# Two scan directions with tokens on partitions, reordered through DRAM; 37 pair tiles in place of 39

### What is the reference?

```python
# layer 0: p = 3x3 mean of the normalised x, as (n, l, c); wm = weight * mask
t = jnp.einsum('nlc,ocd->nlod', p, wm)
y = jnp.einsum('nlod,nld->nlo', t, p) + bias
# layer 1: E = 192 channels, 16 states, 4 directions
xf = xi.reshape(Bs, E, L)                               # order (h, w)
xt = jnp.swapaxes(xi, 2, 3).reshape(Bs, E, L)           # order (w, h)
xs = jnp.stack([xf, xf[..., ::-1], xt, xt[..., ::-1]], axis=1)
...
h = phi * jnp.cumsum(dbx / (phi + 1e-12), axis=3)
y = jnp.einsum('bkdln,bknl->bkdl', h, c) + Ds[None, :, :, None]
y1 = y[:, 0]
y2 = y[:, 1, :, ::-1]
y3 = jnp.swapaxes(y[:, 2].reshape(Bs, E, Ws, Hs), 2, 3).reshape(Bs, E, L)
y4 = jnp.swapaxes(y[:, 3, :, ::-1].reshape(Bs, E, Ws, Hs), 2, 3).reshape(Bs, E, L)
ys = (y1 + y2 + y3 + y4)                                # then a layer norm over E
```

### What does the change do?

Directions 2 and 3 now use the second half's form: tokens on partitions, three products per chunk. ScalarE copies each chunk to SBUF and stores it to DRAM at the rows of its (h, w) places; when all eight stores have landed, two loads bring it back, and VectorE adds it to each chunk of directions 0 and 1 on the way out of PSUM. Between the halves stands a new part, "turn", with rates of its own for the work beside it. Of the pair tiles, the three last (one per group of 32 channels, with half of their pairs unused) become one tile of 96 pairs.

```diff
-DIAG = [... for t in range(5)] for j in range(3)]
+DIAG = [... for t in range(4)] for j in range(3)]
+LAST = [(p, p // Q * Q + (p + Q // 2) % Q) for p in range(C)]
...
-L23_BESIDE = {..., "wh": 0.8, "nat": 0.8, ...}
-L0_BESIDE = {..., "wh": 0.4, "nat": 0.4, ...}
+L23_BESIDE = {..., "wh": 0.8, "turn": 2, "nat": 0.8, ...}
+L0_BESIDE = {..., "wh": 0.3, "turn": 3, "nat": 0.4, ...}
...
 # TensorE
-                for c in range(NCH):
-                    gram(c + 1)
-                    ...
-                    for dst, e in ((pb[:, o:o + CH], slice(0, 128)), (pb[0:EB, o + 256:o + 256 + CH], slice(128, E))):
-                        for b in range(2):
-                            mm(dst, VT[:, NCH + c, b, e], g[:, b, :], start=(b == 0), stop=False)
-                        last = mm(dst, HS[64:128, c, e], chunk(T_c[64:128, :], c), start=False, stop=True)
...
-                    mm(y, g[:, 0, :], VT[:, c, 0, :], start=True, stop=False)
-                    mm(y[:, 0:128], chunk(y34[0], c), KC["k_id"][:, :], start=False, stop=False, skip_group_check=True)
-                    mm(y[:, 128:E], chunk(y34[1], c), KC["k_id"][0:EB, 0:EB], start=False, stop=False, skip_group_check=True)
-                    mm(y, chunk(T_c[0:64, :], c), HS[0:64, c, :], start=False, stop=False)
-                    mm(y, g[:, 1, :], VT[:, c, 1, :], start=False, stop=True).then_inc(ev["w_y"], 1)
+                for q in range(TURNS):
+                    turn, c = 1 - q // NCH, q % NCH
+                    ...
+                    if q >= 2:
+                        done = q - 1
+                        pe.wait_ge(ev["w_o"], s * NCH + min(done, NCH))
+                        if done > NCH:
+                            pe.wait_ge(ev["n_o"], s * NCH + done - NCH)
+                    ...
+                    mm(y, g[:, 0, :], VT[:, turn * NCH + c, 0, :], start=True, stop=False)
+                    mm(y, chunk(T_c[d, :], c), HS[d, c, :], start=False, stop=False)
+                    mm(y, g[:, 1, :], VT[:, turn * NCH + c, 1, :], start=False, stop=True).then_inc(ev["w_y"], 1)
+                    yield "wh" if turn else "nat"
+                    if q == NCH - 1:
+                        yield "turn"
 # ScalarE
+                def store(c):
+                    act.wait_ge(ev["w_o"], s * NCH + c + 1)
+                    to = y_dram.rearrange("(h w) e -> w h e", w=HW)
+                    act.dma_start(to[4 * c:4 * c + 4, :, :], Y34[:, c, :]).then_inc(ev["y_out"], 16)
                 for c in range(NCH):
+                    act.wait_ge(ev["w_y"], s * TURNS + c + 1)
+                    fn(Y34[:, c, :], pb[:, c % 2 * HL:c % 2 * HL + E], ACT.Copy).then_inc(ev["w_o"], 1)
+                    if c:
+                        store(c - 1)
                     yield "wh"
+                store(NCH - 1)
+                yield "turn"
+                act.wait_ge(ev["y_out"], (s + 1) * NCH * 16)
+                for h in range(2):
+                    part = y_dram[h * HL:(h + 1) * HL, :].rearrange("(c p) e -> p c e", p=CH)
+                    act.dma_start(Y34n[:, 4 * h:4 * h + 4, :], part).then_inc(ev["y_in"], 16)
+                yield from parts("nat", NCH)
 # VectorE
+                def natural(c):
+                    dve.wait_ge(ev["w_y"], s * TURNS + NCH + c + 1)
+                    if c % 4 == 0:
+                        dve.wait_ge(ev["y_in"], s * 32 + 32)
+                    o = c % 2 * HL
+                    v.tensor_tensor(YS[:, c, :], pb[:, o:o + E], Y34n[:, c, :], add).then_inc(ev["n_o"], 1)
                 for q in range(1, TURNS):
                     masked(q)
+                    if q > NCH + 1:
+                        natural(q - NCH - 2)
                     yield "wh" if q <= NCH else "nat"
+                    if q == NCH:
+                        yield "turn"
+                natural(NCH - 2)
+                natural(NCH - 1)
                 yield "nat"
```

More of the change, by code:

```diff
@@ L40 @@
 OFF2 = [[(p // 2, 2 * Q + 2 * t + p % 2) for p in range(128)] for t in range(16)]
-DIAG = [[[(Q * j + p // 4, Q * j + (p // 4 + 4 * t + p % 4) % Q) for p in range(128)] for t in range(5)] for j in range(3)]
+DIAG = [[[(Q * j + p // 4, Q * j + (p // 4 + 4 * t + p % 4) % Q) for p in range(128)] for t in range(4)] for j in range(3)]
+LAST = [(p, p // Q * Q + (p + Q // 2) % Q) for p in range(C)]
 PAIRS = [(OFF01[t], 0) for t in range(8)] + [(OFF2[t], 3) for t in range(16)] \
-    + [(DIAG[j][t], j) for j in range(3) for t in range(5)]
+    + [(DIAG[j][t], j) for j in range(3) for t in range(4)] + [(LAST, 4)]
 NPAIR = len(PAIRS)
@@ L47 @@
 NPC = 3
-PCOLS = NPAIR * C // NPC
+PIECE = [0, 13, 25, NPAIR]
 def pair_index():
@@ L97 @@
  inproj in_copied conv xi_sig xi_done x_wh proj tb_nat tb_wh tc_sb
- d_tr d_xb d_mm d_ex d_v ds_sum ds_red flag h_mm h_hs w_g w_gm w_y w_o n_o
+ d_tr d_xb d_mm d_ex d_v ds_sum ds_red flag h_mm h_hs w_g w_gm w_y w_o n_o y_out y_in
  s_mm s_abs s_x s_exp s_u s_t s_dv s_sel s_bc s_act s_step s_acc s_ys s_tr s_out s_own
@@ L113, with hybrid_kernel @@
 PREPARE = 12
-L23_BESIDE = {"in": 3, "conv": 1, "convb": 0.5, "proj": 1.7, "dt": 1, "hs": 1, "wh": 0.8, "nat": 0.8, "ln": 0, "c1": 0, "c2": 0, "se": 0}
-L0_BESIDE = {"in": 0, "conv": 0.6, "convb": 0.6, "proj": 0, "dt": 0.3, "hs": 0.3, "wh": 0.4, "nat": 0.4, "ln": 0.5, "c1": 1, "c2": 0.75, "se": 0}
+L23_BESIDE = {"in": 3, "conv": 1, "convb": 0.5, "proj": 1.7, "dt": 1, "hs": 1, "wh": 0.8, "turn": 2, "nat": 0.8, "ln": 0, "c1": 0, "c2": 0, "se": 0}
+L0_BESIDE = {"in": 0, "conv": 0.6, "convb": 0.6, "proj": 0, "dt": 0.3, "hs": 0.3, "wh": 0.3, "turn": 3, "nat": 0.4, "ln": 0.5, "c1": 1, "c2": 0.75, "se": 0}
 SETUP = 16 * (len([n for n, _, _ in WEIGHTS if not n.startswith("pair")]) + len(CONSTS) - 1)
-def hybrid_kernel(nc, x_dram, out_dram, pool_dram, w, k):
+def hybrid_kernel(nc, x_dram, out_dram, pool_dram, y_dram, w, k):
     with ExitStack() as ctx:
@@ L228, in hybrid_kernel @@
         DLT = rows(18.5, 1.5).rearrange("p (i d e) -> p i d e", i=4, d=2)
-        y34 = [rows(20), rows(21, 1, EB)]
+        Y34, Y34n = (rows(i, 1.5).rearrange("p (c e) -> p c e", c=NCH) for i in (20, 21.5))
         YS = rows(23, 1.5).rearrange("p (c e) -> p c e", c=NCH)
@@ L247, in pair_part @@
         def pair_part(buf, i):
-            return buf[:, i * PCOLS:(i + 1) * PCOLS]
+            return buf[:, PIECE[i] * C:PIECE[i + 1] * C]
         def dcol(i, rows=128):
@@ L351, in spread @@
                         src = pool_rows(4 * Q + 2 * (n - 8), [0, 2 * Q], [L, 2])
-                    else:
-                        src = pool_rows(2 * Q * ((n - 24) // 5) + 4 * ((n - 24) % 5), [L, Q], [L, 4])
-                    sp.dma_start(slot(m), src).then_inc(ev[f"ring{m % NRING}"], 16)
+                    elif n < 36:
+                        src = pool_rows(2 * Q * ((n - 24) // 4) + 4 * ((n - 24) % 4), [L, Q], [L, 4])
+                    else:
+                        src = pool_rows(Q // 2, [2 * Q * L, 3], [L, Q])
+                    sp.dma_start(slot(m, len(PAIRS[n][0])), src).then_inc(ev[f"ring{m % NRING}"], 16)
             spread(0)
@@ L385, in layer0 @@
                     n = s * NPAIR + t
-                    if s == 0 and t % (NPAIR // NPC) == 0:
-                        pe.wait_ge(ev["wsym"], t // (NPAIR // NPC) + 1)
+                    if s == 0 and t in PIECE:
+                        pe.wait_ge(ev["wsym"], PIECE.index(t) + 1)
                     pe.wait_ge(ev["pair_pp"], n + 1)
                     for h, cs in halves:
-                        last = mm(px[0:C, cs], wsym[:, t * C:(t + 1) * C], slot(n)[:, cs],
+                        k = len(PAIRS[t][0])
+                        last = mm(px[0:C, cs], wsym[0:k, t * C:(t + 1) * C], slot(n)[0:k, cs],
                                   start=(t == 0), stop=(t == NPAIR - 1), skip_group_check=True)
@@ L484, in layer1_in @@
                 pe.wait_ge(ev["ds_red"], s + 1)
-                for c in range(NCH):
-                    gram(c + 1)
-                    if c >= 4:
-                        pe.wait_ge(ev["w_o"], s * 4 + c // 2 - 1)
-                    g, o = GM[:, c % 4, :, :], c // 2 % 2 * HL + c % 2 * CH
-                    for dst, e in ((pb[:, o:o + CH], slice(0, 128)), (pb[0:EB, o + 256:o + 256 + CH], slice(128, E))):
-                        for b in range(2):
-                            mm(dst, VT[:, NCH + c, b, e], g[:, b, :], start=(b == 0), stop=False)
-                        last = mm(dst, HS[64:128, c, e], chunk(T_c[64:128, :], c), start=False, stop=True)
-                    last.then_inc(ev["w_y"], 1)
-                    yield "wh"
@@ L498, in layer1_in @@
-                for c in range(NCH):
-                    q = NCH + c
-                    if c + 1 < NCH:
+                for q in range(TURNS):
+                    turn, c = 1 - q // NCH, q % NCH
+                    d = slice(64 * turn, 64 * turn + 64)
+                    if q + 1 < TURNS:
                         gram(q + 1)
                     else:
[L503 to L509, removed]
```

(32 more changed lines are left out.)

### What does the profiler show before the change?

One profiled execution on the slowest core, in us unless ns is written; L12 is line 12 of the kernel. 1 busy time (PEld: TensorE's weight loads), 2 busy tenths in 40 slices (PEclk: granted clock), 3 DMA queues, 4 the chain that ended last, 5 costly groups with the idle time before them and its releaser, 6 DMA issues.

```text
span 1297.0 us, 9350 instructions
## 1 busy us (share of the span) xinstructions
PE 883.1 (68%) x3243; PEld 440.6 (34%) x3243; DVE 692.9 (53%) x1207; ACT 336.1 (26%) x824; POOL 121.0 (9%) x99
## 2 busy tenths in 40 slices
PE   0087727898975449798985349798975368975455
PEld 0022303354323215254323215264323134652233
DVE  7066585024794763335794763334793752238543
ACT  0000023411103325421103325421103346212233
POOL 3000003201000015001000015001000013010000
PEclk9997967999995669799996668799996578597655
DMA  7575505212440052112450052122440000000000
GB/s 301 154 264 171 181 24 179 81 64 71 147 158 12 1 170 65 49 62 82 142 167 13 0 171 65 49 66 91 144 151 0 0 1 1 1 15 0 0 1 12
DMA packets 32190, 107.81 MB, mean 83 GB/s; under 512 B 5560, under 2 KB 6656, under 8 KB 32128
## 3 DMA queue, kind: packets, MB, share of 16 engines
q1 hardware_dynamic: 31680, 105.49, 24.9%
q10 hardware_dynamic: 448, 1.57, 0.4%
HBM read 102.33 MB, written 4.72 MB: 83 GB/s over the span
## 4 chain that ended last, share of the span: by engine, by line
PE 50%; DVE 30%; ACT 8%; issue 5%; SPq 4%; DMA 3%; POOL 0%; DVEq 0%; ACTq 0%; POOLq 0%
PE px L390 14%; DVE arena L1052 11%; DVE ring L1034 4%; PE pb L450 3%; PE pb L493 3%; DMA ring<-pool_dram 3%; SPq L308 2%; PE pa L479 2%; PE pb L494 2%; PE pc L591 2%; PE pc L616 2%; ACT arena L785 1%; PE pa L413 1%; DVE ln L992 1%; PE pb L413 1%
## 5 line engine op out<-in xcount | busy, mean ns | idle before, releaser
L390 PE MATMUL px<-ring,wsym 128*96 128x512 f32 x624 | 314.2, 644 | 123.1 <-DVE ring L1034 122.9
L1034 DVE TENSOR_TENSOR ring<-rep,ring 128x1024 f32<-128x1024 f32 x156 | 194.2, 1256 | 70.0 <-DMA ring<-pool_dram 68.1
L390 PEld LDWEIGHTS px<-ring,wsym 128*96 128x96 f32 x624 | 102.5, 173 | 299.2 <-issue 194.2
L1052 DVE SCALAR_TENSOR_TENSOR arena<-arena,cols 128x1024 f32<-128x1024 f32 (+1 forms) x160 | 187.9, 1174 | 3.2
L1092 DVE TENSOR_TENSOR arena<-pa,k_tri 128x256 f32<-128x256 f32 x64 | 27.2, 424 | 168.4 <-PE pa L479 168.4
L1371 POOL TENSOR_TENSOR arena<-arena 128x384 f32<-128x384 f32 x64 | 71.7, 1129 | 129.2 <-ACT arena L775 129.2
L450 PE MATMUL pb<-w_dt,arena 128*128 128x384 f32 x128 | 59.5, 548 | 0.0
L572 PE MATMUL pa<-arena,w_c 128*96 128x512 f32 x48 | 33.5, 836 | 35.5 <-ACT arena L851 35.5
L851 ACT ACTIVATE arena<-arena,derived 128x1024 f32<-128x1024 f32 x12 | 14.9, 1240 | 158.5 <-DVE arena L1052 158.5
L493 PE MATMUL pb<-arena 128*128 128x128 f32 (+1 forms) x256 | 50.1, 325 | 0.0
L626 PE MATMUL pc<-k_id,XN 128*96 128x128 f32 x64 | 22.5, 425 | 40.5 <-ACT XN L722 40.2
(11 more groups left out here) (228 smaller groups left out, 1285.0 us busy)
## 6 DMA issues: line engine op xcount, KB each, us to landing
ring<-pool_dram SPq DMA_DIRECT2D x156, 512.0 KB, 4.3
rep<-pool_dram SPq DMA_DIRECT2D x12, 512.0 KB, 5.1
pool_dram<-pooled SPq DMA_DIRECT2D x24, 128.0 KB, 2.4
rep<-pool_dram SPq DMA_DIRECT2D x8, 256.0 KB, 8.4
wsym<-pair_w_dram SPq DMA_DIRECT2D x3, 624.0 KB, 10.0
arena<-pair_m_dram SPq DMA_DIRECT2D x3, 624.0 KB, 10.1
arena<-pair_wt_dram SPq DMA_DIRECT2D x3, 624.0 KB, 11.2
arena<-pair_mt_dram SPq DMA_DIRECT2D x3, 624.0 KB, 12.5
```

The costliest lines, as they stand in the source:

```text
L390: last = mm(px[0:C, cs], wsym[:, t * C:(t + 1) * C], slot(n)[:, cs], start=(t == 0), stop=(t == NPAIR - 1), skip_group_check=True)
L1034: v.tensor_tensor(slot(n), row(rep, PAIRS[t][1]), slot(n), mul).then_inc(ev["pair_pp"], 1)
L1052: ins = v.scalar_tensor_tensor(img(acc), src, w, img(acc), mul, add)
```

### How long did it take before?

| | |
|---|---|
| time, median of 3 runs | 1288.6 us (1279.11 to 1289.98) |
| profiled execution: its own time, span | 1298.74 us, 1297.0 us |
| busy share: TensorE, VectorE, ScalarE, GpSimd | 68%, 53%, 26%, 9% |
| mean granted TensorE clock | 0.814 |
| sample 1's scan, 547 to 604 us: TensorE busy, granted clock | 54.02 us of 57, 1.00 |
| the stretch behind it, 604 to 644 us: TensorE, VectorE busy | 32.20 us, 30.15 us of 40 |

### What was expected?

TensorE was taken to set the pace in the state-space turns. Matmuls -37, pair tiles -11, moved-in tiles +3, open DRAM trip +8, lower clock +6 sum to -31 us, so 1258 us; range 1242 to 1275 us.

### Faster or slower?

Change in run time: +0.7%.

| | before | changed |
|---|---|---|
| time, median of 20 runs | 1291.18 us | 1302.97 us |
| profiled execution: its own time, span | 1298.74 us, 1297.0 us | 1303.45 us, 1301.6 us |
| mean granted TensorE clock over the span | 0.814 | 0.786 |

The ratio is 1.007, with a 95% interval of 1.0037 to 1.0104: slower by 0.7% (by the medians 11.8 us), where 31 us less (2.4%) was forecast. The runs of the changed kernel fall in two groups, seven of 1287 to 1292 us with a mean granted clock of 0.790 to 0.795, and thirteen of 1300 to 1313 us at 0.773 to 0.792 (the profiled execution is of the second), and all ratios here leave out the slowest runs of each kernel, so that they can differ from the ratio of two medians by some tenths of a per cent.

What follows compares the result with a forecast made beforehand.

Steps and rivals of the forecast that it cites:

- TensorE as the bound: State-space turns: TensorE busy nearly always at full clock; dropping two identity matmuls saves 0.58 us per chunk, 37 us in all.
- VectorE's eight added adds run beside TensorE: Second half of each scan: VectorE's eight added additions run beside TensorE; the sum gives them no term.
- Sample 3's clock: The forecast's only clock term: lower clock after the stalls around the DRAM round trip, 6 us, an estimate.
- The trip through DRAM: Between the halves: copy, store, wait, load take 9 to 10 us; some 1 us open in samples 0 to 2, 5 in sample 3.
- The dropped pair tiles: Two tiles fewer: 1.72 us each in sample 0's first layer, 1.26 us each in later convolutions, 11 us saved.
- The way to a slower kernel that the forecast named: Small-row transfers take 15 us or more, TensorE stalls 6 us per turn, then half clock: near 1320 us; slower by over 1%: 0.05.

### Why was the prediction wrong?

The forecast was 31 us faster; the change made the kernel 0.7% slower (ratio 1.007, 1.0037 to 1.0104). **The main cause: what TensorE's shorter products saved in the four scans of layer 1 (28 us at the full clock) was more than paid back in the same scans, which became 20.2 us longer (about 10 of it six pair tiles that moved in), while the rest of the program became 15.6 us shorter. The largest payment is VectorE's branch at the end of each scan, which came out from beside the matmuls: 2.6 to 3.3 us in each of four samples, 12 us in all. The next is the clock of sample 3's scan, which has no pair tiles beside it: in the traced execution it ran nearly all of its 67.7 us at the 1.2 GHz level (granted clock 0.52), which cost an estimated 25 us there, against 14 us in the traced execution of the kernel before.** Eight dense tile products put between that scan's chunks in both kernels lifted the clock to 0.94 and 0.97 and made the kernels level (1296.69 and 1296.64 us). With the branch also put ahead of the last two additions the changed kernel took 1289.66 us, 7.0 us less than both, though in another series; in the traces its four scans took 10.4 us less than with the added products alone.

Point by point:

- **TensorE as the bound: right, but the saving was mis-sized.** The forecast took the two identity products, which added the stored sum of directions 2 and 3, at 0.58 us of a chunk's 2.43. A chunk fell from 2.42 to 1.98 us, 0.44, since the product over 64 rows that took 0.38 us behind an identity product takes 0.52 now. That is 28 us in 64 chunks instead of 37.
- **"VectorE's eight added adds run beside TensorE": this step failed.** These additions bring the stored sum to each chunk of directions 0 and 1. The last addition of each sample waits for the last chunk product, and VectorE, which works in order, can read its flag and branch only behind it. From the last product to the layer norm's statistics it took 1.3, 1.6, 1.2 and 1.1 us before and 4.6, 4.2, 4.2 and 4.3 us after the change. With the branch put ahead of the last two additions it took 2.1, 1.7, 2.4 and 0.3 us. The forecast counted the additions' length and not what stands behind them in VectorE's program. The other additions are not free either: they stand ahead of pair tiles in VectorE's order, and TensorE's waits for these tiles in sample 1 rose from 1.1 to 3.6 us (1.6 of them behind the last product).
- **Sample 3's clock: failed.** The forecast gave 6 us to low clock after waits in the turn, the new part between the halves. The clock fell two to three microseconds into the scan, long before the turn, and stayed: from 1136 to 1166 us TensorE was busy 27.42 us of 30 and the granted clock was 0.50, the 1.2 GHz level, with the new chunk products alone. With pair-tile products between them, in samples 1 and 2, it was 0.97. The Trainium skill (TensorE: Matmul & The Clock Gate, the part on the HAM clock gate) says that the default state is throttled "and activity releases the throttle". Here an engine busy nearly all the time was not released for 30 us, so the measurement decides.
- **That the change makes this clock lower is not shown.** When the clock falls differs between executions of scans with the same products. The old products ran at the low level from 1107 to 1137 us and then at the full clock in the kernel before, but at the full clock first and low from 1124 us to the end in the old kernel with 37 tiles (0.71). The new products fell at once in two traces (0.52) and only some 20 us into the scan in a third, that with the branch put ahead (0.71, 50.8 us). In the three traces without added products that fell at once TensorE had waited 1.0 us for ScalarE at the scan's start, in the two others 0.6 us; that wait lies ahead of the rewritten part, and its effect on the clock was not tested. So the 11 us between 25 and 14 are the difference of two executions, and part of them may be luck.
- **The trip through DRAM: in part.** The forecast put it at 9 to 10 us, of which 1 us would stay open in each of samples 0 to 2 and 5 us in sample 3. In sample 0 it took 13.8 us. Without the stores and loads the scan became 5.1 us shorter in sample 0 and 0.4 to 0.5 us shorter in samples 1 and 3; the whole kernel's ratio was 1.0021 (0.9985 to 1.0057) instead of 1.007. Why sample 0 differs is not shown: its two loads took 7.4 us to land (median) beside ring loads, in samples 1 and 2, also beside ring loads, 4.3 and 3.8, and in sample 3, which has none, 3.5. The Trainium skill (Trainium Kernel Development and Optimization, Key Constraints) says that queues of different engines run on the same 16 DMA engines and interleave; the landing times agree with it, but do not single it out.
- **The dropped pair tiles: seen in traces, not in the times.** The forecast took 11 us for them. The old kernel with 37 tiles and nothing else changed took 1290.58 us beside 1292.48, ratio 1.0036 (0.9989 to 1.0084). In its trace the three stretches between scans were 1.2 to 4.6 us shorter than in the kernel before, 8.9 us in all (7.5 forecast), but the first layer of sample 0, where 3.4 us were forecast, was not, and its scans, at other clocks, were 1.2 us longer.
- **The way to a slower kernel that the forecast named** (TensorE waits for the trip, then half clock for the second half) did happen, but in sample 0 only, 2.75 us of waiting and one tile at 3.62 us; it is a small part of the loss.

What stays open: what lets the clock of sample 3's scan fall and rise. Added dense products lift it; nothing else was tried. And with the clock held up and the branch ahead, the change gains 7.0 us where its matmuls are 28 us shorter. Sample 0's trip takes 5 us of that; two tiles more in each of three scans, at 1.72 us on TensorE against 1.25 us on VectorE later, about 3; the longer waits for tiles (about 1 us ahead of the last product in each of samples 1 and 2), a granted clock of 0.97 for 1.00 in samples 1 and 2 (an estimated 1.6 us each, 3% of some 54) and the wait of 2.3 us in sample 3's turn, some 7 more. These are estimates from single traces, and no run takes them out one by one. They leave more than 7.0 us; the two traced executions differ by 16.2 us (spans of 1299.4 and 1283.2), which is nearer to it, and the rest is open.

### What carries over to other kernels?

When work is moved from one in-order engine to another, look at what stands behind it in the second engine's program: a branch, a flag or a first instruction of the next stage that used to run early now waits for the moved work's last input. Price a saving of matmuls stage by stage at the clock that the stage is granted, and above all in the last sample, where no pair tiles are interleaved. A gain in busy time (here 23.5 us of TensorE) is not a gain until the end of the stage has moved.

### What did the runs show of the hardware?

More work made a stretch shorter: with eight tile products (16 us of TensorE) added, sample 3's scan went from 67.7 to 58.6 us, as its granted clock rose from 0.52 to 0.94. The low level held for 30 us while TensorE was busy nearly all the time in the changed kernel's sample 3:

```profile
1136.00:1166.00 30.00, 27.42 (x77) 15.66 (x76) 5.27 (x15) 1.08 (x2) 0.00 (x0) 0.50 0.13 41
```

In the kernel before the same level ended in mid-scan, with TensorE busy throughout:

```profile
1120.00:1137.00 17.00, 17.00 (x79) 11.89 (x78) 2.36 (x5) 2.96 (x6) 0.00 (x0) 0.50 0.00 0
1137.00:1160.00 23.00, 22.30 (x138) 16.42 (x136) 5.36 (x12) 5.00 (x13) 0.00 (x0) 0.99 0.06 18
```

And a chunk of three products and two small Gram matrices takes 1.98 us at the full clock and 3.54 us at the low one, as these two starts of a Gram matrix in sample 3 of the changed kernel show (timeline, TensorE):

```profile
1115.48 0.80 PE L483 MATMUL pa<-arena 32*128 32x128 f32 x4
...
1119.02 0.80 PE L483 MATMUL pa<-arena 32*128 32x128 f32 x4
```
